# Linear attention and a quantised layer on one core: the score products as three fp16 products

### What is the reference?

```python
xn = layernorm(x)
phi_q, phi_k = elu(xn @ Wq.T) + 1, elu(xn @ Wk.T) + 1; v = xn @ Wv.T      # per head of 32
A = tril(einsum('bhncd,bhnsd->bhncs', phi_q, phi_k))                       # the scores, per chunk
num = A @ v + phi_q @ S_prev;  den = A.sum(-1) + phi_q @ Z_prev + 1e-6     # S, Z: sums over earlier chunks
attn = (num / den) @ Wp.T + bp
u = xn @ Hadamard; scale = max(|u|) / 7                                    # per token
ffn = (clip(round(u / scale), -8, 7) * scale) @ ternary(weight).T
out = x + attn + ffn
```

### Which lines change?

The scores are formed from fp16 high and low parts, as high key by high query, high key by low query and low key by high query, accumulated in PSUM. The keys' parts exist already. ScalarE makes the queries' high parts chunk by chunk, VectorE the low parts of chunks 0 and 1, GpSimd those of chunks 2 and 3. GpSimd no longer makes any low part of the next group's input; VectorE makes all four. VectorE's first quantisation moves behind the last butterfly, the next group's variance behind the first mask and the low part of chunk 1, and the quantisations stand one to a chunk. ScalarE rounds chunk 1 before it normalises the first tile of the next input.

```diff
--- before.py
+++ after.py
@@ -118,6 +118,7 @@
         k_tok = sb("k_tok", [P, TILES, E], F32)
         k_hi, k_lo = sb("k_hi", [P, KC, GROUP], F16), sb("k_lo", [P, KC, GROUP], F16)
         kt_hi, kt_lo = sb("kt_hi", [P, TILES, E], F16), sb("kt_lo", [P, TILES, E], F16)
+        q_hi, q_lo = sb("q_hi", [P, 2, KC, CHUNK], F16), sb("q_lo", [P, 2, KC, CHUNK], F16)
         a_sb = sb("a_sb", [P, KC, HPB * CHUNK], F32)
         s_diag = sb("s_diag", [P, 2, KC * PAIR], F32)
         z_cum = sb("z_cum", [P, KC, GROUP], F32)
@@ -214,6 +215,8 @@
         khi_ready = [sem(f"khi_ready{m}") for m in range(KC)]
         klo_ready = [sem(f"klo_ready{m}") for m in range(KC)]
         k_turned = sem("k_turned")
+        qhi_ready = sem("qhi_ready")
+        qlo_early, qlo_late = sem("qlo_early"), sem("qlo_late")
         ktok_ready = sem("ktok_ready")
         kv_full = sem("kv_full")
         s_ready = sem("s_ready")
@@ -447,9 +450,11 @@
                     pool.tensor_tensor(y_lo[:, j % 2, :], y_sb[:, 0, :], y_hi[:, j % 2, :],
                                        ALU.subtract).then_inc(ylo_ready, 1)
 
-                def next_low(t):
-                    pool.wait_ge(xn_ready, TILES * (i + 1) + t + 1)
-                    pool.tensor_tensor(xl[:, t, :], xn[:, t, :], xh[:, t, :], ALU.subtract).then_inc(xlo_ready[t], 1)
+                def query_low(j):
+                    pool.wait_ge(qhi_ready, TILES * i + j + 1)
+                    wait(pool, a_full, TILES * i + j - 1)
+                    pool.tensor_tensor(q_lo[:, j % 2, :, :], phi_q[:, :, cols(j)], q_hi[:, j % 2, :, :],
+                                      ALU.subtract).then_inc(qlo_late, 1)
 
                 key_low(0)
                 key_low(1)
@@ -461,21 +466,19 @@
                 keys_by_token(0)
                 for t in range(TILES):
                     last_butterfly(i, t)
+                keys_by_token(1)
                 if not last:
                     layer_norm_rstd(i + 1)
-                keys_by_token(1)
                 keys_by_token(2)
+                query_low(2)
                 y_low(0)
                 scale_ffn(0)
                 keys_by_token(3)
                 y_low(1)
-                if not last:
-                    next_low(2)
+                query_low(3)
                 scale_ffn(1)
                 add_residual(i, 0)
                 y_low(2)
-                if not last:
-                    next_low(3)
                 scale_ffn(2)
                 add_residual(i, 1)
                 y_low(3)
@@ -596,6 +599,12 @@
                     wait(act, qt_ready[(j + 2) % TILES], 16 * (i + j // 2))
                     act.activation(q16[:, j % 2, :], u_round[:, j, :], ACT.Copy, bias=-ROUND).then_inc(q_cast[j], 1)
 
+                def query_high(j):
+                    if j == 0:
+                        act.wait_ge(q_ready, KC * (i + 1))
+                    wait(act, a_full, TILES * i + j - 1)
+                    act.activation(q_hi[:, j % 2, :, :], phi_q[:, :, cols(j)], ACT.Copy).then_inc(qhi_ready, 1)
+
                 def next_x(t):
                     if not last:
                         layer_norm_apply(i + 1, t, xhi_ready[t])
@@ -606,19 +615,23 @@
                 act.wait_ge(den_full, i + 1)
                 wait(act, inv_stored, 16 * i)
                 act.activation(den[:], ps_y[1][:, 0:DEN_COLS], ACT.Identity, bias=eps_scaled[:, 0:1]).then_inc(den_ready, 1)
+                query_high(0)
                 values(1)
                 hadamard_odd(2)
                 hadamard_odd(3)
+                query_high(1)
                 move_residual()
 
                 round_off(0)
                 values(2)
+                query_high(2)
+                round_off(1)
                 next_x(0)
-                round_off(1)
                 next_x(1)
 
                 y_high(0)
                 values(3)
+                query_high(3)
                 next_x(2)
                 drain_ffn(i, 0)
                 round_off(2)
@@ -779,19 +792,24 @@
                     dve.wait_ge(u_small, 3 * at + 2)
                     dve.reciprocal(u_inv[:, t:t + 1], u_max[:, t:t + 1]).then_inc(u_small, 1)
 
+                def query_low(j):
+                    dve.wait_ge(qhi_ready, TILES * i + j + 1)
+                    wait(dve, a_full, TILES * i + j - 1)
+                    dve.tensor_tensor(q_lo[:, j % 2, :, :], phi_q[:, :, cols(j)], q_hi[:, j % 2, :, :],
+                                      ALU.subtract).then_inc(qlo_early, 1)
+
                 butterfly(0)
                 butterfly(1)
                 if not last:
                     layer_norm_stats(i + 1, TILES - 1)
                 dve.wait_ge(den_ready, i + 1)
                 dve.reciprocal(den[:], den[:]).then_inc(inv_ready, 1)
-                quantise(0)
+                query_low(0)
                 butterfly(2)
                 if not last:
                     dve.wait_ge(ln_stats, 10 * (i + 1) + TILES)
                 butterfly(3)
-                if not last:
-                    layer_norm_variance(i + 1)
+                quantise(0)
                 if first:
                     dve.wait_ge(ternt_done, KC)
                     dve.memset(ps_kv, 0.0).then_inc(kv_clear, 1)
@@ -828,14 +846,16 @@
                         low_part(i + 1, t, xlo_ready[t])
 
                 mask_scores(0)
+                query_low(1)
+                if not last:
+                    layer_norm_variance(i + 1)
                 add_state(0)
                 quantise(1)
-                quantise(2)
                 divide(0)
 
                 mask_scores(1)
                 add_state(1)
-                quantise(3)
+                quantise(2)
                 next_low(0)
                 next_low(1)
                 divide(1)
@@ -843,6 +863,9 @@
                 mask_scores(2)
                 add_projections(i, 0)
                 add_state(2)
+                quantise(3)
+                next_low(2)
+                next_low(3)
                 divide(2)
 
                 mask_scores(3)
@@ -1001,14 +1024,18 @@
                     if j == 0:
                         pe.wait_ge(u_pairs, 2 * (TILES * i + 2))
                         pe.wait_ge(v_ready, TILES * i + 2)
-                        pe.wait_ge(q_ready, KC * (i + 1))
+                        for m in range(KC):
+                            pe.wait_ge(klo_ready[m], TILES * (i + 1))
                     else:
                         pe.wait_ge(a_ready, 2 * (TILES * i + j))
+                    pe.wait_ge(qlo_early if j < 2 else qlo_late, 2 * i + j % 2 + 1)
                     for m in range(KC):
-                        for h in range(HPB):
-                            rows = slice(h * HEAD_DIM, (h + 1) * HEAD_DIM)
-                            mm = pe.matmul(ps_r[:, h, m * CHUNK:(m + 1) * CHUNK], phi_k[rows, m, cols(j)],
-                                           phi_q[rows, m, cols(j)], start=True, stop=True, skip_group_check=True)
+                        for at, (k_part, q_part) in enumerate(((k_hi, q_hi), (k_hi, q_lo), (k_lo, q_hi))):
+                            for h in range(HPB):
+                                rows = slice(h * HEAD_DIM, (h + 1) * HEAD_DIM)
+                                mm = pe.matmul(ps_r[:, h, m * CHUNK:(m + 1) * CHUNK], k_part[rows, m, cols(j)],
+                                               q_part[rows, j % 2, m, :], start=(at == 0), stop=(at == 2),
+                                               skip_group_check=True)
                     mm.then_inc(a_full, 1)
 
                 def carried_values(j):
```

### What does the profiler show before the change?

One profiled execution on the slowest core, in us unless ns is written; L12 is line 12 of the kernel. 1 busy time (PEld: TensorE's weight loads), 2 busy tenths in 40 slices (PEclk: granted clock), 3 DMA queues, 4 the chain that ended last, 5 costly groups with the idle time before them and its releaser, 6 DMA issues.

```text
span 2011.0 us, 61249 instructions
## 1 busy us (share of the span) xinstructions
PE 1973.5 (98%) x24146; PEld 1060.1 (53%) x24146; DVE 1631.5 (81%) x2446; ACT 1194.0 (59%) x2007; POOL 1342.2 (67%) x1185
## 2 busy tenths in 40 slices
PE   4999999999999999999999999999999999999999
PEld 3555555555555555555555555555555555555555
DVE  7888778878778878788887788787788787888876
ACT  4655656656556656556555566565566565565554
POOL 4666766666766667666667666667666676666675
PEclk8999999999999999999999999999999999999999
DMA  4443334343334334244333343343443343444333
GB/s 153 88 99 89 94 75 115 100 102 92 80 88 113 97 91 103 60 114 105 97 91 88 81 115 98 100 96 75 93 110 97 88 106 61 115 105 98 91 64 86
DMA packets 399770, 191.63 MB, mean 95 GB/s; under 512 B 355968, under 2 KB 356096, under 8 KB 399744
## 3 DMA queue, kind: packets, MB, share of 16 engines
q1 hardware_dynamic: 399744, 191.27, 39.7%
HBM read 72.68 MB, written 34.60 MB: 53 GB/s over the span
## 4 chain that ended last, share of the span: by engine, by line
PE 93%; DVE 4%; issue 1%; DMA 1%; ACT 1%; POOL 1%; SPq 0%; DVEq 0%; POOLq 0%; ACTq 0%
PE ps_r L894 32%; PE ps_o L894 18%; PE ps_r L960 8%; PE ps_o L960 8%; PE ps_r L1010 7%; PE ps_y L1050 6%; PE ps_o L916 6%; PE ps_y L1020 4%; PE ps_t L1038 2%; PE ps_y L951 2%; DVE z_cum L746 1%; PE ps_y L894 1%; DVE phi_k L737 0%; DMA z_cum<-den_rows 0%; DVE w_abs L674 0%
## 5 line engine op out<-in xcount | busy, mean ns | idle before, releaser
L545 ACT ACTIVATE phi_e<-ps_r,g_neg 128x512 f32<-128x512 f32 x256 | 175.8, 687 | 309.2 <-PE ps_r L894 306.7
L803 DVE TENSOR_TENSOR a_sb<-ps_r,causal 128x1024 f32<-128x1024 f32 x256 | 300.6, 1215 | 25.6 <-PE ps_r L1010 25.6
L436 POOL TENSOR_TENSOR k_tok<-kt_hi,kt_lo 128x512 f32<-128x512 f16 x128 | 147.8, 1165 | 222.0 <-DVE z_cum L757 216.3
L442 POOL TENSOR_TENSOR ffn<-ffn,ws_row 128x512 f32<-128x512 f32 x128 | 169.3, 1322 | 173.7 <-ACT ffn L524 173.7
L746 DVE TENSOR_TENSOR_SCAN z_cum<-phi_k,z_carry 128x512 f32<-128x512 f32 x128 | 271.3, 2120 | 8.1 <-DVE phi_k L737 0.6
L397 POOL TENSOR_TENSOR o_sb<-both,xb 128x512 f32<-128x512 f32 x127 | 203.3, 1601 | 68.8 <-DVE both L659 68.8
L524 ACT ACTIVATE ffn<-ps_o,u_max 128x512 f32<-128x512 f32 x127 | 87.1, 686 | 231.1 <-PE ps_o L916 231.1
L430 POOL TENSOR_TENSOR k_lo<-phi_k,k_hi 128x512 f16<-128x512 f32 x128 | 203.8, 1612 | 27.3 <-ACT k_hi L533 27.3
L447 POOL TENSOR_TENSOR y_lo<-y_sb,y_hi 128x512 f16<-128x512 f32 x128 | 148.4, 1159 | 109.3 <-ACT y_hi L588 109.3
L388 POOL TENSOR_TENSOR u_round<-u_pair 128x256 f32<-128x256 f32 x256 | 178.1, 727 | 33.0 <-DVE u_pair L767 33.0
L547 ACT ACTIVATE phi_z<-ps_r,phi_scale,g_qk 128x512 f32<-128x512 f32 x256 | 197.2, 770 | 0.0
(11 more groups left out here) (201 smaller groups left out, 4561.0 us busy)
## 6 DMA issues: line engine op xcount, KB each, us to landing
x_in<-in_L_attn_x_dram SPq DMA_DIRECT2D x32, 1024.0 KB, 5.4
z_cum<-den_rows SPq DMA_DIRECT2D x128, 256.0 KB, 4.5
out_dram<-o_sb SPq DMA_DIRECT2D x31, 1024.0 KB, 4.6
xt_hi<-xh SPq DMA_TRANSPOSE x128, 2.4
xt_lo<-xl SPq DMA_TRANSPOSE x128, 2.4
kt_hi<-k_hi SPq DMA_TRANSPOSE x128, 3.9
kt_lo<-k_lo SPq DMA_TRANSPOSE x128, 3.0
qt<-q SPq DMA_TRANSPOSE x128, 2.4
```

What stands on the lines that cost most here:

```text
L436: pool.tensor_tensor(k_tok[:, j, :], kt_hi[:, j, :], kt_lo[:, j, :], ALU.add).then_inc(ktok_ready, 1)
L442: pool.tensor_tensor(ffn[:, j % 2, :], ffn[:, j % 2, :], ws_row[:], ALU.mult).then_inc(ffn_ready, 1)
L545: act.activation(phi_e[:, m % 2, :], ps_p[m % 2], ACT.Relu, scale=g_neg[:, w:w + 1]).then_inc(parts, 1)
L803: dve.tensor_tensor(a_sb[:, 2 * b:2 * b + 2, :].rearrange("p m (h n) -> p h m n", h=HPB), ps_r[:, :, 2 * b * CHUNK:2 * (b + 1) * CHUNK].re ...
```

### What were the times without the change?

| what | value |
|---|---|
| device time, median of three (lowest to highest) | 2010.69 us (2009.64 to 2011.07) |
| the profiled execution: its own time, its span | 2012.77 us, 2011.0 us |
| TensorE busy | 1973.5 us, 98% of the span |
| VectorE, GpSimd, ScalarE busy | 1631.5 us (81%), 1342.2 us (67%), 1194.0 us (59%) |
| TensorE's share of the chain of work that ended last | 93% |
| the scores (line 1010) in that chain | 7% of the span |
| the next input's low parts on VectorE (line 664), two of them in a row | 1.29 us |
| one quantisation on VectorE, from the start of one maximum (line 774) to the start of the next, 1062.80 to 1063.79 | 0.99 us |
| adding a chunk's key-value product to the state on VectorE (line 824) | 0.41 us |

### What was predicted before the run?

TensorE was taken to bound the kernel. A start 2.4 us later, less 0.54 us from the scores of chunks 2 and 3, gave about 1.9 us a group, 59 us over 31 groups: 2070 us, 8 in 10 between 2046 and 2090.

### What happened to the run time?

The edit cost 4.8% of the run time.

The changed kernel takes 2106.41 us (2105.24 to 2108.32, four runs) beside 2010.88 us for the kernel before: a ratio of 1.0476, 95% interval 1.0458 to 1.0494. It is 95.5 us slower, near 3.1 us for each of the 31 groups that normalise a next input. The mean granted clock of the profiled run fell from 0.995 to 0.978.

The account below looks back on a forecast made before the run.

Parts of the forecast that it names:

- That the order and not the scores decides: ScalarE's drain of chunk 3's values, with rounding put first, makes TensorE wait, whatever the first two scores save; slower 0.90.
- The size of the delay: Quantised layer of chunk 0 on TensorE: starts 2.4 us later than before, as the drain ends at 1070.86.
- The scores: New fp16 scores on TensorE: floor 0.67 us a chunk, taken as 0.83 with gaps, against 1.10; saves 0.27 a chunk.
- chunks 0 and 1 would give nothing back: Scores ahead of TensorE's wait for the drain: only chunks 2 and 3 give back, 0.54 us.
- The net of 1.9 us a group: Whole group: 2.4 us later start, 0.54 us given back by chunks 2 and 3; 59 us over 31 groups.
- The low part of chunk 3 on GpSimd, named as barely in time: GpSimd, behind chunk 1's y low part: barely in time for chunk 3's scores, could add time; no size given.
- The strongest way to the other side: ScalarE's and VectorE's pieces close up or start earlier, chunk 3's values drain in time: 1976 us; faster 0.07.

### Why was the prediction wrong?

The main cause of the 95.5 us is one late drain in each group. ScalarE takes chunk 3's values out of the PSUM bank that TensorE needs for the quantised layer of chunk 0, and the new order of VectorE and ScalarE ends that drain 16.69 instead of 14.28 us behind the denominators. TensorE waited 2.6 us for it in each of 31 groups, 80.9 us in all. Behind the pause it worked at half clock for some 3 us in 25 of these groups; in the other six the clock held, and TensorE waited 1.0 us for a sum on VectorE that empties the same bank. Of some 3.1 us a group, the later start less the shorter scores is 1.6, and the slow work or that sum is the rest. The new order alone, with the old scores, cost 50 us; delaying that drain alone by two input tiles in the kernel before took it from 2011.92 to 2144.41 us.

- **That the order and not the scores decides: right.** Forecast was that the drain moves past the point where TensorE wants it, because rounding chunk 1 now stands ahead of two input tiles and behind VectorE's second quantisation. With the old order put back and the new scores kept the kernel took 2005.73 us; with the new order and the old scores 2061.91 us.
- **The size of the delay: right.** The sum gave a start of the quantised layer of chunk 0 that is 2.4 us later; it was 2.26 us.
- **The scores: right within 0.05 us.** Taken as 0.83 us a chunk, they took 0.78, against 1.10 before. Forecast was also that chunks 0 and 1 would give nothing back, as they lie ahead of the wait; that held.
- **The net of 1.9 us a group: wrong.** This is the step that failed. It added 2.4 us of delay, took off 0.54 for the scores of chunks 2 and 3, and put everything behind the pause at nothing: TensorE would go on at full speed, and VectorE, which had got a quantisation and two low parts more in chunk 2, would be in time. With the measured delay and scores the net is 2.26 - 0.64 = 1.6 us. In 25 groups the granted clock then fell to 0.50, and the three pieces behind the pause, the quantised layer, chunk 1's values and chunk 2's scores, took 4.37 us (1.18 + 1.87 + 1.32, in one group) instead of 2.76 (0.97 + 1.01 + 0.78), 1.6 us more; two other such groups show 1.4 and 1.6 us. In the other six groups the clock held and TensorE waited 1.0 us for the sum on VectorE. Groups of the first kind are 3.2 us longer than before, of the second 2.7 us: 25 x 3.2 + 6 x 2.7 = 96 us, and 95.5 were measured.
- **What the clock alone is worth here: less than 1.6 us a group.** The two extra costs stand in for each other: no group shows both, and where the slow work held TensorE back, the sum on VectorE was in time. Had the clock held in every group, an estimate from the six is 31 x 2.7 = 84 us over the kernel before, near 2095 us.
- **What shows these terms:** in the kernel before, moving one input tile ahead of the drain (a pause near 1.3 us) gave 2051.89 us at a mean clock of 0.999, moving two (2.7 us) 2144.41 us at 0.968. The second tile is 1.4 us of work and cost 2.98 us a group. For the sum on VectorE it is the trace: in the changed kernel TensorE waited for it six times, in the six groups whose clock held, and with the next input's variance and first tile put back in front it waited for it in all 31, at a clock of 0.999.
- **The low part of chunk 3 on GpSimd, named as barely in time: not seen in the changed kernel,** where it ended at 1191.95 and chunk 3's scores began at 1193.98 in the group read. With the old order back it ended at 1073.31, the scores began at 1073.45, and TensorE lost some 0.2 us a group.
- **The strongest way to the other side, a drain in time and 1976 us:** it did not come even when the order was put back. That kernel took 2005.73 us, as the drain there still comes 0.7 us after TensorE wants it, which takes back what the first two chunks' scores save and part of what the last two do.

What stays open: what the changed kernel would take with the drain in time and VectorE in time too; no run removes both waits with the rest of the order kept. Exchanging the drain and its neighbour on ScalarE shortened the pause by 0.5 us and gave 12.7 us: the clock fell in 17 of 31 groups, TensorE waited up to 1.2 us for the sum on VectorE in the 14 others, and a group took 63.8 us either way. Putting the next input's variance and first tile back in front cut the pause to 0.7 us and kept the clock at 0.999, but VectorE was then late in other places, 1.0 us a group at that sum, and the kernel took 2067.72 us. Open too is why the clock fell after some pauses and held after others of the same length.

### What carries over to other kernels?

Before moving work between or along busy engines, look for the drain that frees the PSUM bank which the bounding engine wants next, write down its margin (here 0.3 us), and add up the new chain to it from rows. When the sum says that TensorE will pause, look beyond the pause: here one of 1.7 us cost itself alone, while one of 2.7 us in the kernel before cost some 1.6 us more in work at half clock. Look also for the next wait in line: where the clock held in the changed kernel, a late sum on VectorE took 1.0 of the 1.6 us, so ending the slow work alone would have gained little. A saving on the bounding engine that lies ahead of such a wait is worth nothing until the chain that ends the wait is shorter too.

### What did the hardware show that was not expected?

The clock after a pause does not follow from its length alone. Pauses of 1.3 and 1.7 us left the granted clock at 1.00 in all 31 groups of their kernels. Pauses of 2.1 us were followed by 0.50 in 17 of 31 groups, pauses of 2.6 us in 25 of 31 and pauses of 2.7 us in 29 of 31, while within each kernel all these pauses have the same length.

One VectorE instruction, 128x512 of fp32 less fp16, took 0.67 to 0.70 us in some places and up to 1.76 in others. In the changed kernel with the next input's variance and first tile put back in front it ran beside GpSimd's sum of the keys' parts, whose two instructions took 2.72 us there and 2.28 in one group of the kernel before. First VectorE, then GpSimd in that stretch:

```profile
1092.32 1.33 DVE L798 TENSOR_TENSOR q_lo<-phi_q,q_hi 128x512 f16<-128x512 f32 x1
```

```profile
1091.94 2.72 POOL L439 TENSOR_TENSOR k_tok<-kt_hi,kt_lo 128x512 f32<-128x512 f16 x2
```

The Trainium skill, page "SBUF — State Buffer", section "SBUF: two separate sides", says that a VectorE instruction with two inputs in SBUF and a GpSimd instruction that reads SBUF lock one pair of ports against each other, so that one waits while the other's instruction runs. These two rows agree with it, both being longer together. In the changed kernel it meets the two low parts of the next input in chunk 2. In the group in which the sum on VectorE came late they took 2.68 us, beside two instructions of GpSimd, and in the group in which it came in time 1.30 us, where GpSimd's next instruction began only after the second of them had begun.
